# Splitting the score maxima on GpSimd instead of VectorE, and turning them one maximum later, in two shared-key attentions

**Profile.** How to read it: one execution, slowest core, us unless ns; L and a number is a source line. 1 busy time by engine, 2 the same in 40 slices (tenths; PEclk the granted TensorE clock), 3 DMA queues, 4 the chain that set the end, 5 groups by cost and what they waited for, 6 DMA issues and landing times. The chain is left out here.

```text
span 3797.4 us, 60296 instructions
## 1 busy us (share of the span) xinstructions
PE 3134.7 (83%) x15890; PEld 2163.7 (57%) x15894; DVE 2297.3 (60%) x3970; ACT 1812.1 (48%) x3138; POOL 532.5 (14%) x1034
## 2 busy tenths in 40 slices
PE   3339998789972799928899699899898689979998
PEld 2127776644451588823333377788786333337886
DVE  6964445455443333358899454566566789956555
ACT  5553333434430355525777433566432577763343
POOL 2420000024432100040000030122111000010000
PEclk7659998879985899968999799999999799989999
DMA  4324444654361333343221252567543322212223
GB/s 143 137 99 139 138 136 146 237 123 112 81 236 41 125 105 110 105 149 104 53 53 47 76 205 91 196 235 243 191 136 108 129 53 53 55 32 82 95 96 114
DMA packets 259119, 456.42 MB, mean 120 GB/s; under 512 B 90852, under 2 KB 90980, under 8 KB 258450
## 3 DMA queue, kind: packets, MB, share of 16 engines
q1 hardware_dynamic: 225650, 338.40, 29.2%
q0 software_dynamic: 22480, 96.23, 7.4%
q10 hardware_dynamic: 10864, 20.45, 1.4%
HBM read 342.73 MB, written 109.58 MB: 119 GB/s over the span
## 5 line engine op out<-in xcount | busy, mean ns | idle before, releaser
L1699 DVE TENSOR_REDUCE at_maxima<-psum 128x1 f32<-128x512 f32 (+1 forms) x768 | 613.9, 860 | 51.1 <-PE psum L1600 48.9
L1678 ACT ACTIVATE at_probs<-psum 128x512 f32<-128x512 f32 x1024 | 528.7, 605 | 231.1 <-PE psum L1616 230.1
L1616 PE MATMUL psum<-at_qT,at_kT 50*128 50x512 f32 x1024 | 384.9, 457 | 91.4 <-ACT at_probs L1678 49.0
L585 PE MATMUL psum<-f_xT_hi,ffn_w_hi 128*128 x1024 | 407.3, 398 | 9.9 <-DVE ffn_w_lo L498 2.2
L585 PE MATMUL psum<-f_xT_lo,ffn_w_hi 128*128 x1024 | 406.6, 397 | 0.0
L1600 PE MATMUL psum<-at_kT,at_qT 48*128 48x512 f32 x1024 | 384.8, 476 | 9.9 <-DVE at_maxima L1699 7.9
L1616 PEld LDWEIGHTS psum<-at_qT,at_kT 50*128 50x128 f32 x1024 | 173.6, 190 | 384.6 <-ACT at_probs L1678 285.3
L1629 PE MATMUL psum<-at_probs,at_vals 128*32 128x512 f32 x2048 | 281.1, 622 | 0.0
L602 PE MATMUL psum<-ffn_w_hi,ffn_hid_hi 128*128 128x512 f32 x768 | 269.3, 391 | 1.3 <-ACT ffn_hid_hi L648 1.3
L393 PE MATMUL psum<-ident,n_normed 128*128 128x128 f32 x512 | 104.1, 376 | 199.0 <-ACT n_normed L356 161.2
L490 ACT ACTIVATE ffn_w_hi<-ffn_w_raw 128x512 fp32r<-128x512 f32 x262 | 161.5, 633 | 156.6 <-PE psum L607 100.1
(11 more groups left out here) (381 smaller groups left out, 6799.5 us busy)
## 6 DMA issues: line engine op xcount, KB each, us to landing
ffn_w_raw<-in_stream SPq DMA_DIRECT2D x262, 256.0 KB, 2.8
ffn_w_hi<-quantized SPq DMA_DIRECT2D x66, 512.0 KB, 3.6
ffn_w_hi<-quantized SPq DMA_DIRECT2D x65, 256.0 KB, 3.2
at_qT<-q_hi SPq DMA_DIRECT2D x256, 64.0 KB, 2.2
ffn2a_w_raw<-in_shared2a SPq DMA_DIRECT2D x26, 512.0 KB, 3.6
ffn2b_w_raw<-in_shared2b SPq DMA_DIRECT2D x26, 512.0 KB, 3.6
qz_raw<-in_stream SPq DMA_DIRECT2D x17, 768.0 KB, 4.2
quantized<-qz_quant POOLq DMA_DIRECT2D x16, 768.0 KB, 3.5
```

Source lines behind the costliest of these rows:

```text
L585: mm = pe.matmul(hid_ps[h][s][0:n, :], wt[s][:, w], xt[:, c, bass.ds(b * S, S)], start=(c == 0 and i == 0), stop=(c == DC - 1 and i == len ...
L1616: pe.matmul(scoreT[turn_of(n)][:, :], kT[r][half(h % 2, USED + 2), t * P:(t + 1) * P], qT[r][half(h % 2, USED + 2), h // 2, :], start=True ...
L1678: act.activation(probs[n % RING][:, :], scoreT[turn_of(n)][:, :], ACT.Exp, scale=factor).then_inc(exped, 1)
L1699: dve.tensor_reduce(maxima[:, h:h + banks, t], scores, AX.X, ALU.max).then_inc(maxed, 1)
```

**Old kernel.**

- time, median of 3 runs: 3834.05 us (3814.02 to 3841.87)
- profiled execution, its own time: 3799.18 us
- its span: 3797.4 us
- TensorE busy: 3134.7 us (83%)
- VectorE busy: 2297.3 us (60%)
- ScalarE busy: 1812.1 us (48%)
- GpSimd busy: 532.5 us (14%)
- first shared-key stage, 1715 to 2130 us: PE / DVE / ACT / POOL busy: 360.23 / 347.62 / 283.58 / 33.41 us
- second, 2950 to 3360 us: PE / DVE / ACT / POOL busy: 352.19 / 354.29 / 284.37 / 30.90 us

**Reference program.**

```python
def _L3_xattn_ref(q, k, v):          # q: layernorm(x); k = v: ctx_512 (4, 512, 128)
    QH, KVH = (32, 8)
    D = E // QH                      # 16
    G = QH // KVH                    # 4
    qh = q.reshape(b, s, KVH, G, D).transpose(0, 2, 3, 1, 4)
    kh = k.reshape(b, s, KVH, D).transpose(0, 2, 1, 3)
    vh = v.reshape(b, s, KVH, D).transpose(0, 2, 1, 3)
    scale = 1.0 / jnp.sqrt(jnp.float32(D))
    scores = jnp.einsum('bkgsd,bktd->bkgst', qh, kh) * scale
    attn = jax.nn.softmax(scores, axis=-1) / DROPOUT      # DROPOUT = 1.0
    out = jnp.einsum('bkgst,bktd->bkgsd', attn, vh)
    return out.transpose(0, 3, 1, 2, 4).reshape(b, s, E)
```

**Modification.** The rounded part and the rest of the maxima are made by GpSimd (`tensor_tensor` with ones, then a subtraction) instead of VectorE (a copy, then a subtraction). There are two tiles of maxima, used in turn by even and odd groups. VectorE keeps the transpose, which now comes after its first maximum of the next group, where split and transpose came before it. In the queue of GpSimd the split stands ahead of the copy of the values and of the addition.

```diff
-        maxima, inv = sb("maxima", [P, H, TB]), sb("inv", [P, TB, H])
+        maxima, inv = [sb(f"maxima{r}", [P, H, TB]) for r in range(2)], sb("inv", [P, TB, H])
...
-            def max_set(g, m):
+            def max_set(g, place, m):
...
-                dve.tensor_reduce(maxima[:, h:h + banks, t], scores, AX.X, ALU.max).then_inc(maxed, 1)
-
-            def split_maxima(g, place):
-                hi, lo = split[:, :, 0, :], split[:, :, 1, :]
-                dve.wait_ge(maxed, 3 + len(SETS) * (g + 1))
-                if not (isinstance(g, int) and g < 1):
-                    dve.wait_ge(max_turned, g)
-                dve.tensor_copy(hi, maxima[:, :, :]).then_inc(max_split, 1)
-                dve.wait_ge(max_split, 2 * g + 1)
-                dve.tensor_tensor(lo, maxima[:, :, :], hi.bitcast(F32), ALU.subtract).then_inc(max_split, 1)
+                dve.tensor_reduce(maxima[place % 2][:, h:h + banks, t], scores, AX.X, ALU.max).then_inc(maxed, 1)
+
+            def turn_maxima(g, place):
                 dve.wait_ge(max_split, 2 * g + 2)
                 if not (isinstance(g, int) and g < 2):
                     dve.wait_ge(max_out, DMA * (g - 1))
...
             for m in range(len(SETS)):
-                max_set(0, m)
-            split_maxima(0, 0)
+                max_set(0, 0, m)
             for m in range(len(SETS)):
-                max_set(1, m)
+                max_set(1, 1, m)
+                if m == 0:
+                    turn_maxima(0, 0)
 
             def slot(s, place, j, ahead):
-                if ahead >= 1:
-                    split_maxima(s + 1, place + 1)
                 for m in range(len(SETS)):
                     if ahead >= 2:
-                        max_set(s + 2, m)
+                        max_set(s + 2, place + 2, m)
+                    if m == 0 and ahead >= 1:
+                        turn_maxima(s + 1, place + 1)
                     if m == set_of(RES) and not is_first(s):
                         finish(s - 1)
...
         @block.gpsimd
         def _(pool):
+
+            def split_maxima(g, place):
+                hi, lo, top = split[:, :, 0, :], split[:, :, 1, :], maxima[place % 2][:, :, :]
+                pool.wait_ge(maxed, 3 + len(SETS) * (g + 1))
+                if not (isinstance(g, int) and g < 1):
+                    pool.wait_ge(max_turned, g)
+                pool.tensor_tensor(hi, top, k.ones[:, 0:H * TB].rearrange("p (h t) -> p h t", h=H), ALU.mult).then_inc(max_split, 1)
+                pool.wait_ge(max_split, 2 * g + 1)
+                pool.tensor_tensor(lo, top, hi.bitcast(F32), ALU.subtract).then_inc(max_split, 1)
...
             pool.wait_ge(consts, 4)
             keep_values(0, 0)
+            split_maxima(0, 0)
 
             def slot(s, place, j, ahead):
                 if ahead >= 1:
+                    split_maxima(s + 1, place + 1)
                     keep_values(s + 1, place + 1)
                 if not is_first(s):
                     add(s - 1, place - 1, j)
```

**Predicted.** The prediction took a one-slot loop through the late transpose and DMA queue as the bound: about 12.8 us a slot against 12.0, +48 us over some 60 slots, taken as +44: 3878 us, range 3805 to 3925 us.

**Outcome.** New time over old: 1.0135, so slower.

The changed kernel takes 3875.62 us (median of 4 runs, 3869.36 to 3878.30); the kernel before, run beside it, 3825.52 us. The ratio is 1.0135, with a 95% interval of 1.0104 to 1.0166: it is slower by about 50 us. The profiled execution of after has a span of 3867.7 us.

A forecast was written before the change was run, and what follows sets the result against it.

The forecast's parts named there:

- The mechanism: In both attentions, the transpose and send of group s+1 stand behind group s+2's first maximum, closing a one-slot loop: +48 us.
- The sum of the loop: Per slot: 0.92 + 1.22 + 0.3 + 8.8 + 1.4 = 12.6 us, about 12.8 with slower queues, against 12.0.
- The freed VectorE: Two 175 ns instructions fewer per group, about 0.5 us with gaps; about 30 us over 62 slots if DVE set the pace.
- GpSimd hidden: POOL's two small instructions should hide under the first maximum of the next group; no separate time given.
- The other side: DVE runs behind TensorE at the slot's edge, loop keeps slack, 0.5 us per slot returns: 3804 us; faster by over 1%: 0.13.
- the late puts: In SyncE's queue, send to end of four puts takes 8.78 us; they land 1.42 us later, only then slot s+1 starts.
- The clock: More waiting of TensorE in the attentions may also cost granted clock; no separate size given.

**Why the prediction was right.**

The prediction was 3878 us, slower by over 1% as the likeliest case; measured were 3875.62 us, 1.35% above the kernel before (1.04 to 1.66%). The mechanism was the forecast one. That the times agree to 2 us is in part luck: the prediction added 44 us to 3834 us, while the change cost 50.1 us on a kernel that took 3825.52 us beside it, and the two differences nearly cancel.

**The main cause, outright.** In a slot (slot s) TensorE works on one group of 16 score blocks, group s, and on the plain scores of group s+2. The change put the transpose of group s+1's maxima behind the first maximum of group s+2, which needs score blocks that TensorE makes only once slot s has begun. The DMA that sends the maxima to DRAM waits for the transpose, and behind this send, in one queue worked through in order, stand the twelve loads of later operands and the four puts, the DMAs that bring the maxima back. The next slot can't start before the puts have landed. That closes a loop of one slot: 1.03 us to the first maximum, 1.14 us to the transpose, 0.23 us to the send, 9.06 us of queue, 1.43 us to land, 12.89 us in all in the slot read, where the median slot had taken 11.6 us. The median slot went from 11.65 to 12.70 us in one stage and from 11.58 to 12.66 us in the other, and the two stages together grew by 57.4 us. With the transpose put back ahead of that maximum, and the split left on GpSimd, the kernel took 1.0009 of the time of before (interval 0.9989 to 1.0029); with the split back on VectorE and the transpose left behind the maximum it took 1.0210 (1.0169 to 1.0251). With all of the change kept and the twelve loads moved ahead of the send it took 0.9982 (0.9961 to 1.0002), and with half of the loads left out 0.9970 (0.9948 to 0.9993). So neither the late transpose nor GpSimd costs by itself; what costs is the late transpose with the queue's work behind it.

While the send waits for the transpose nothing behind it in the queue is issued: 119.7 us in 31 waits in the first stage after the change, against 96.4 us in 31 before. The Trainium skill, "DMA: Bandwidth & Descriptors", section "Anatomy of one DMA — SWDGE (gpsimd) path", says that a DMA's wait on a semaphore is made by the sequencer that issues it and not by the DMA engines. That section follows a DMA issued by GpSimd; here, where SyncE issues, the trace agrees with it.

**The sum of the loop: right.** The loop was forecast at 12.6 us, from one slot of the trace of before, and the slots at 12.8 us with the slower ones. Measured: 12.89 us in one slot, medians of 12.70 and 12.66 us, means of 12.76 us in the first stage and 13.11 us in the second, whose first distance alone was 24.29 us (25.48 us before the change). The means of before were 11.85 and 12.17 us, so the base of 12.0 us was right and the slots grew by 0.93 us each, not 0.8 us. The forecast of +48 us for the two stages, cut to +44 us, met 57.4 us in the profiled executions and about 50 us in the medians of the timed ones: a little too small, and cutting it for slots that had been long anyway went the wrong way.

**The freed VectorE: no gain of 30 us showed.** The prediction allowed 30 us for the half microsecond taken from VectorE in each group, "if DVE set the pace". Nothing shows that it did. With the whole change kept and the loads moved ahead of the send, so that the queue no longer bound, the time was 0.9982 of before with an interval that holds 1 and ends at 0.9961, which is 15 us; the stages of the profiled executions were 4.8 and 2.3 us shorter than before (362.6 against 367.4 us, 375.1 against 377.4 us). The slots were then 11.54 us, a length that many slots of before had too (11.54 or 11.55 us in ten of 62), with the split on VectorE. As the kernel before was not run with this order of the queue, and half of the loads left out gave a gain just clear of noise (0.9970, 0.9948 to 0.9993), a few microseconds from the freed VectorE are neither shown nor ruled out.

**GpSimd hidden: right.** Its two instructions of 222 ns ended 2.1 us before the transpose began in the slot read, and the transposes of 300 us waited 0.0 us for them. The Trainium skill, "GPSIMD Engine Reference", section "Engine selection", puts GpSimd at about half of VectorE's speed for element-wise operations of two inputs. At 16 elements a partition the trace shows less of a gap: 222 ns against 175 ns for the same subtraction.

**The other side: its condition did not hold.** The strongest way to a faster kernel was that VectorE runs behind TensorE at the slot's edge, so that the first maximum can start at once. After the change VectorE waited at that edge for the scores, 1.55 us in the slot read, and its waits for TensorE ahead of such maxima grew from 13.3 to 48.2 us in 300 us.

**What the prediction did not see: the loads have no more slack than the puts.** It named the late puts alone. Moving the puts ahead of the loads, which would have mended that, made the changed kernel slower still, 1.0326 of before, with median slots of 13.49 and 13.78 us: TensorE then waited for the loads, which it needs one slot after their issue, 36.5 us in 23 waits in the first stage. The kernel before lost by it too, 1.0107.

**The clock: a part, not told apart.** The prediction held it possible that waits of TensorE cost granted clock. Three slots of the changed kernel in a row: start and end, length, then the busy us of TensorE's matmuls, its weight loads, VectorE, ScalarE and GpSimd, then the mean granted clock (1.00 is the level of 2.4 GHz, 0.50 that of 1.2 GHz), the busy share of the DMA engines and GB/s:

```profile
1808.40:1821.30 12.90, 10.79 (x68) 4.40 (x68) 10.39 (x15) 8.75 (x17) 1.54 (x5) 1.00 0.21 50
1821.30:1835.20 13.90, 13.48 (x68) 5.31 (x68) 9.77 (x14) 8.80 (x17) 0.97 (x2) 0.75 0.19 47
1835.00:1848.00 13.00, 10.91 (x72) 4.15 (x68) 11.32 (x17) 9.02 (x18) 1.75 (x6) 1.00 0.22 49
```

The middle one, which began with TensorE having waited 1.29 us, ran for a part at the lower level, has the same 68 matmuls as the one before it with 2.7 us more of busy time, and was 1.0 us longer. Such slots occur in the kernel before too (14.23 us long, at 0.88). Over the 31 slot lengths of the first stage TensorE was busy 329.1 us with 2046 matmuls before the change, at a mean clock of 0.96, and 341.3 us with 2044 after it, at 0.93; with the loads moved ahead of the send it was 325.2 us at 0.96. In the second stage the clock was 0.98 before and 0.94 after. So the lower clock came with the longer slots and went with them. The slot of 12.89 us and the third one above ran at 1.00, so the loop makes slots of that length without it; how much of the 50 us the lower clock adds was not isolated.

**What to carry to other kernels.**

Before an instruction is moved behind another in one engine's order, ask what the other waits for: if it waits for work of the same step, everything downstream of the moved one joins a loop of one step, and the sum around that loop, in-order DMA queue included, is a new lower bound of the step. In a queue worked through in order, put what depends on nothing new ahead of the entry that has to wait, and check for each entry how many steps ahead of its use it is really issued, before calling any of them early. A fuller engine is not the pacing one for being the fullest: here half a microsecond taken from VectorE in every slot bought nothing clear of noise (0.9982 of before, 0.9961 to 1.0002, with the queue's order mended too), and 0.73 us of waiting in the place of that half microsecond cost nothing clear of noise (1.0009, 0.9989 to 1.0029).

**What was not expected of the hardware.**

The queue that issues small DMAs can be busy for most of a step while the engines that move the bytes are busy for a fifth of it. One load takes the queue of SyncE about 0.45 us from its start to the next one's start (1811.40, 1811.83, 1812.29 in the changed kernel), a put 2.56 / 4 = 0.64 us, and the last put has landed 1.43 us after its issue ended. So twelve loads, four puts and the send make the queue busy for 9 of the slot's 11.6 us, although the DMA engines are busy about 20% of the time in the same stretch. With six loads in the place of twelve the way from the send to the end of the puts was 3.1 us shorter; that halves the bytes too, so number and size are not told apart. The order of these few entries alone moved the changed kernel from 0.9982 over 1.0135 to 1.0326 of the time of before.
